# Feed-forward ELU: positive part and exponential both made by ScalarE from PSUM, joined by one VectorE instruction

### Which function is being tuned?

```python
def _encoder_forward(x, Wq, Wk, Wv, Wo, proj, W1, b1, W2, b2, ln1_g, ln1_b, ln2_g, ln2_b):
    ...
    out1 = _layernorm(x + attn_out, ln1_g, ln1_b)
    h = jax.nn.elu(out1 @ W1 + b1)
    ffn_out = h @ W2 + b2
    return _layernorm(out1 + ffn_out, ln2_g, ln2_b)
...
h = _layernorm(x, axis=-1) * (1 + ca) + sa
x = x + ga * _L0_attn_ref(h, ...)
h = _layernorm(x, axis=-1) * (1 + cb) + sb
x = x + gb * _L0_ffn_ref(h, ...)
```

### What was edited?

Before, ScalarE wrote z = pF + b1, VectorE wrote min(z, 0), ScalarE took its exponential in place, and VectorE made max(exp - 1, z). Now ScalarE makes relu(pF + b1) and exp(pF + b1), four instructions of 128x256 each, both straight from PSUM, and VectorE makes min(exp, 1) + relu, which is ELU + 1. The PSUM banks are given back to TensorE with the exponentials' end. The added 1 is taken out ahead: the column sums of W2 are subtracted from b2, which goes into the first norm's shift, and b1 is corrected for that. This needs four one-column matmuls and a small subtraction in the keys stage, and moves the old four matmuls one iteration later.

```diff
--- before.py
+++ after.py
@@ -210,7 +210,7 @@
         made, c_turned, c_kept, c_exp, c_ready = (opening(n) for n in ("made", "c_turned", "c_kept", "c_exp", "c_ready"))
         proj_turned, proj_kept, vec, mod_made, mod_raw, mod_kept = (
             opening(n) for n in ("proj_turned", "proj_kept", "vec", "mod_made", "mod_raw", "mod_kept"))
-        bias_moved = opening("bias_moved")
+        bias_moved, bias_made = opening("bias_moved"), opening("bias_made")
         grouped, high_ready, wk_first, wk_split, kept_dve, kept_act = (opening(n) for n in ("grouped", "high_ready", "wk_first", "wk_split", "kept_dve", "kept_act"))
         block = ctx.enter_context(nc.Block())
         x, mod, ident = w["x"], w["mod"], w["ident"]
@@ -358,6 +358,7 @@
                     V.tensor_scalar(mod[:, :, GAB], gt[:, 0, 0, :], ln2[:, 1:2], None, MUL)
                     V.tensor_scalar(mod[:, :, GB], gt[:, 1, 0, :], 1.0 / WSCALE, None, MUL)
 
+                    dve.wait_ge(bias_made, 1)
                     V.tensor_tensor(w["ln1"][:, 1:2], bias2[:, 0:1], bias2[:, 1:2], ADD)
 
             def maximum(b, q, j, u):
@@ -462,6 +463,9 @@
                     keep("vO2", heads_out("vO2"))
                 if b == BIAS:
                     dve.wait_ge(bias_moved, 1)
+                    V.tensor_tensor(bias2[:, 0:1], bias2[:, 0:1], moved[:, 0:1], SUB).then_inc(bias_made, 1)
+                if b == BIAS + 1:
+                    dve.wait_ge(bias_moved, 2)
                     V.tensor_tensor(w["b1"][:], w["b1"][:], moved, SUB)
                 if inside(b, BATCH):
                     batch_max(b, par)
@@ -709,6 +713,11 @@
                 if b == BIAS:
                     pe.wait_ge(loaded_ffn, 128)
                     for f in range(FC):
+                        last = nc.tensor.matmul(moved[:, 0:1], w["w2"][:, f, :], w["ones"][:, 0:1], start=(f == 0), stop=(f == FC - 1))
+                    last.then_inc(bias_moved, 1)
+                if b == BIAS + 1:
+                    pe.wait_ge(bias_made, 1)
+                    for f in range(FC):
                         last = nc.tensor.matmul(moved[:, f:f + 1], w1[:, f * P:(f + 1) * P], bias2[:, 0:1], start=True, stop=True)
                     last.then_inc(bias_moved, 1)
                 if inside(before, BATCH):
@@ -1203,7 +1212,7 @@
     xn_ready = [t.sem(f"xn_ready{i}") for i in range(3)]
     turned = [t.sem(f"turned{i}") for i in range(3)]
     o1_split, o1_ready, y_ready, h2T_ready = t.sem("o1_split"), t.sem("o1_ready"), t.sem("y_ready"), t.sem("h2T_ready")
-    f1_ready, z_ready, min_ready, e_ready, hid_ready = (t.sem(n) for n in ("f1_ready", "z_ready", "min_ready", "e_ready", "hid_ready"))
+    f1_ready, e_ready, hid_ready = (t.sem(n) for n in ("f1_ready", "e_ready", "hid_ready"))
     x2_ready, y_back, xm_ready, h2_back, h2_ready = (t.sem(n) for n in ("x2_ready", "y_back", "xm_ready", "h2_back", "h2_ready"))
     cov_ready = t.sem("cov_ready")
     w_turned, w_kept = t.sem("w_turned"), t.sem("w_kept")
@@ -1292,16 +1301,11 @@
 
                 dve.wait_ge(e_ready, b + 1)
                 wait_free(dve, x2_ready, b)
-                nc.vector.scalar_tensor_tensor(hid[:, b % 2, :, :], ez[:, b % 2, :, :], -1.0, z[:, b % 2, :, :], ADD, MAX).then_inc(hid_ready, 1)
+                nc.vector.scalar_tensor_tensor(hid[:, b % 2, :, :], ez[:, b % 2, :, :], 1.0, z[:, b % 2, :, :], MIN, ADD).then_inc(hid_ready, 1)
             b = it - SECOND
             if inside(b, BATCH):
                 dve.wait_ge(x2_ready, b + 1)
             gather(1, b)
-            b = it - FIRST
-            if inside(b, BATCH):
-                dve.wait_ge(z_ready, (b + 1) * FC)
-                wait_free(dve, hid_ready, b)
-                nc.vector.tensor_scalar(ez[:, b % 2, :, :], z[:, b % 2, :, :], 0.0, None, MIN).then_inc(min_ready, 1)
             aggregate(1, it - SECOND)
             if it == SECOND:
                 for k in range(2):
@@ -1358,7 +1362,10 @@
                 act.wait_ge(f1_ready, b + 1)
                 wait_free(act, hid_ready, b)
                 for f in range(FC):
-                    nc.scalar.activation(z[:, b % 2, f, :], pF[:, f, :], ACT.Identity, bias=w["b1"][:, f:f + 1]).then_inc(z_ready, 1)
+                    nc.scalar.activation(z[:, b % 2, f, :], pF[:, f, :], ACT.Relu, bias=w["b1"][:, f:f + 1])
+                for f in range(FC):
+                    last = nc.scalar.activation(ez[:, b % 2, f, :], pF[:, f, :], ACT.Exp, bias=w["b1"][:, f:f + 1])
+                last.then_inc(e_ready, 1)
 
         def keep_o1(b):
 
@@ -1392,10 +1399,6 @@
                 act.wait_ge(h2_back, b + 1)
                 wait_free(act, cov_ready, b)
                 nc.scalar.activation(h2[:, b % 2, :, 0:D], pXf[:, 0:JT, :], ACT.Copy).then_inc(h2_ready, 1)
-            b = it - FIRST
-            if inside(b, BATCH):
-                act.wait_ge(min_ready, b + 1)
-                nc.scalar.activation(ez[:, b % 2, :, :], ez[:, b % 2, :, :], ACT.Exp).then_inc(e_ready, 1)
 
             n = it - EXPERTS
             if inside(n, LOCAL_TILES):
@@ -1442,7 +1445,7 @@
                 pe.wait_ge(o1_split, b + 1)
                 if b == 0:
                     pe.wait_ge(queries["q_squared"], 2 * TILES)
-                wait_free(pe, z_ready, b, per=FC, depth=1)
+                wait_free(pe, e_ready, b, depth=1)
                 for f in range(FC):
                     last = passes(nc, pF[:, f, :], [part[:, f * P:(f + 1) * P] for part in w["w1s"]], [part[:, b % 2, :] for part in o1s])
                 last.then_inc(f1_ready, 1)
@@ -1500,7 +1503,7 @@
             n = it - EXPERTS
             if inside(n, LOCAL_TILES):
 
-                pe.wait_ge(z_ready, BATCH * FC)
+                pe.wait_ge(e_ready, BATCH)
                 wait_free(pe, gelu_ready, n, depth=1)
                 for e in range(EB):
                     last = nc.tensor.matmul(pG[:, e, :], w["downT"][:, e, :], w["h2T"][:, n // JT, n % JT * P:(n % JT + 1) * P], start=True, stop=True)
```

### What does the profiler show before the change?

How to read it: one execution, slowest core, us unless ns; L and a number is a source line. 1 busy time by engine, 2 the same in 40 slices (tenths; PEclk the granted TensorE clock), 3 DMA queues, 4 the chain that set the end, 5 groups by cost and what they waited for, 6 DMA issues and landing times. The chain is left out here.

```text
span 681.8 us, 12768 instructions; the slowest of 8 cores (679.7 to 681.8 us)
## 1 busy us (share of the span) xinstructions
PE 593.5 (87%) x4079; PEld 463.5 (68%) x4079; DVE 526.4 (77%) x1490; ACT 379.2 (56%) x733; POOL 463.2 (68%) x563
## 2 busy tenths in 40 slices
PE   5999899999997799999999999789999977827577
PEld 5765556565644588778877788678888866405567
DVE  3778877777753888888888888977988864589964
ACT  3675667676753556565565665547777743123331
POOL 3367675767641889999999999943788642257770
PEclk9999999999998799999999999989999999555656
DMA  8300000000002110111240121000000000000000
GB/s 223 81 2 1 2 0 2 2 0 1 2 0 67 32 32 32 32 43 52 54 150 33 32 62 33 1 1 1 1 1 1 1 2 1 0 1 1 5 5 9
DMA packets 12577, 17.12 MB, mean 25 GB/s; under 512 B 2096, under 2 KB 9184, under 8 KB 12384
## 3 DMA queue, kind: packets, MB, share of 16 engines
q1 hardware_dynamic: 12512, 16.32, 8.4%
HBM read 15.92 MB, written 0.33 MB: 24 GB/s over the span
## 5 line engine op out<-in xcount | busy, mean ns | idle before, releaser
L1017 POOL TENSOR_TENSOR qry_weigh<-qry_qf,qry_ksb 128x512 f32<-128x512 f32 x64 | 96.7, 1511 | 0.2 <-POOL qry_wsum L1021 0.2
L1061 ACT ACTIVATE qry_qf<-qry_qf 128x512 f32<-128x512 f32 x64 | 40.2, 628 | 84.2 <-DVE qry_qf L951 84.1
L523 POOL TENSOR_TENSOR key_half<-key_sq 128x256 f32<-128x256 f32 x64 | 46.8, 732 | 57.6 <-ACT key_sq L762 57.6
L1166 PEld LDWEIGHTS mid_O<-w_G,qry_qnT 128*128 128x128 f32 x512 | 62.6, 194 | 4.8 <-ACT qry_qnT L1085 2.0
L1021 POOL TENSOR_TENSOR qry_wsum<-qry_weigh 128x256 f32<-128x256 f32 x64 | 60.7, 949 | 6.5 <-DVE qry_den L958 1.5
L1166 PE MATMUL mid_O<-w_G,qry_qnT 128*128 128x128 f32 x512 | 63.4, 277 | 1.5 <-ACT qry_qnT L1085 1.5
L658 PE MATMUL key_pG<-key_arg,w_h 128*128 128x512 f32 x128 | 61.7, 607 | 1.7 <-ACT key_arg L768 1.7
L1009 POOL TENSOR_TENSOR qry_shift<-qry_sq 128x256 f32<-128x256 f32 x64 | 46.9, 732 | 22.9 <-ACT qry_sq L1055 11.9
L369 DVE TENSOR_REDUCE key_rmax<-key_pD 128x1 f32<-128x512 f32 x64 | 43.9, 685 | 18.1 <-PE key_pD L91 18.1
L963 DVE SCALAR_TENSOR_TENSOR qry_qn<-qry_qf,qry_den 128x1024 f32<-128x1024 f32 x32 | 52.1, 1628 | 1.1
L386 DVE TENSOR_TENSOR key_arg<-key_pD,key_diag 128x512 f32<-128x512 f32 x64 | 44.3, 692 | 2.2
(11 more groups left out here) (311 smaller groups left out, 1763.0 us busy)
## 6 DMA issues: line engine op xcount, KB each, us to landing
qry_ksb<-ks_rows SPq DMA_DIRECT2D x16, 512.0 KB, 4.2
w_wq<-in_L_ffn_w_q SPq DMA_DIRECT2D x1, 1024.0 KB, 11.6
w_x<-in_L_attn_x SPq DMA_DIRECT2D x1, 768.0 KB, 10.2
w_G<-in_L_attn_Wk SPq DMA_DIRECT2D x1, 512.0 KB, 3.5
w_G<-in_L_attn_Wq SPq DMA_DIRECT2D x1, 512.0 KB, 7.6
w_G<-in_L_attn_Wv SPq DMA_DIRECT2D x1, 512.0 KB, 10.1
w_G<-in_L_attn_Wo SPq DMA_DIRECT2D x1, 512.0 KB, 10.6
w_down<-in_L_ffn_down_embed SPq DMA_DIRECT2D x1, 512.0 KB, 10.4
```

The source lines that it names most:

```text
L523: nc.gpsimd.tensor_tensor(half[:, u, :, :], heads[:, :, 0:DH // 2], heads[:, :, DH // 2:DH], ADD).then_inc(sq_halved, 1)
L1017: nc.gpsimd.tensor_tensor(weigh[:, cols], qf[:, n % 3, cols], ksb[:, b % 2, cols], MUL).then_inc(weighed, 1)
L1166: last = nc.tensor.matmul(pO[:, 0, 0:D], qnT[:, p, :], kv[:, b, p, :], start=(p == 0), stop=(p == PAIRS - 1))
```

### How fast was the old version?

| | before |
|---|---|
| time, median of 3 (us) | 687.6 (687.5 to 687.62) |
| profiled execution: its own time, span of its slowest core (us) | 683.72, 681.8 |
| spans of all cores (us) | 679.7 to 681.8 |
| granted TensorE clock, mean, by core | 0.917 to 0.924 |
| busy: PE, DVE, ACT, POOL (us) | 593.5, 526.4, 379.2, 463.2 |
| feed-forward stage: first and last start of `keep_z` (us) | 455.1, 541.2 |

### What was expected?

The prediction took a ring of split, first matmul, `keep_z` and `keep_o1` to bound the feed-forward stage. 13 us for its iterations, about 1 back at the last batch and 0.5 for keys summed to +13: 701 us, range 694 to 709.

### What happened to the run time?

Change in run time: +2.6%.

| | before | after |
|---|---|---|
| time, median (us) | 687.55 | 704.3 (703.53 to 704.98) |
| ratio after to before | | 1.0265, 95% interval 1.0236 to 1.0294 |
| profiled execution: its own time, span of its slowest core (us) | 683.72, 681.8 | 704.26, 702.5 |
| median span of the cores of each die (us) | 680.3, 680.7 | 696.0, 700.0 |
| busy: PE, DVE, ACT, POOL (us) | 593.5, 526.4, 379.2, 463.2 | 600.7, 517.6, 387.9, 450.7 |

The account below looks back on a forecast made before the run.

Parts of the forecast that it names:

- the new ring: Feed-forward iteration: four exponentials between `keep_z` and `keep_o1` add about 1.45 us, making 7.3 us, estimated 6.8 after savings.
- the old one: Feed-forward iteration before: split, first matmul, `keep_z`, `keep_o1` and split again set the pace at 5.85 us.
- what comes back: GpSimd's split may run at 0.73 us, not 1.50; TensorE's other steps then bind, for an estimated 6.8 us iteration.
- 13 or 14 iterations: Feed-forward iterations with this order: together they cost 13 us at 0.95 us each, 20 us at 1.45.
- VectorE's min counted for nothing: Feed-forward stage: the change takes 0.82 us of min from VectorE per batch, which isn't in the pace-setting ring.
- strongest way to the other side: Feed-forward: VectorE's order sets pace, TensorE binds next at 5.3 us, 16 iterations save 0.4 each: 681 us; faster: chance 0.05.
- The shorter chain at the last batch: End of the feed-forward stage: the last batch's shorter chain gives back about 1 us, an estimate.
- the extra small matmuls and the subtraction in the keys stage: Keys stage: the small matmuls cost 0.5 us, an estimate.

### Why was the prediction right on the new ring, wrong on the old one and short at the start?

**The main cause.** The change put the exponentials into a ring of dependences that closes in each feed-forward iteration: GpSimd's split of the normalised rows, TensorE's first matmul, ScalarE's copy out of PSUM, ScalarE's eviction of the next batch's rows, and the split again. ScalarE runs in program order; the four exponentials (1.43 us) now stand between the copy and the eviction, and this ring sets the pace of the changed kernel. The old exponential of 1.06 us was outside it: it ran while TensorE made its first matmul. The steady iteration went from 5.85 to 6.78 us. With these four instructions moved behind the next three evictions, and nothing else, it was 6.24 us and the time 8.3 us less (704.3 to 696.0). In two kernels without VectorE's min that differ only in where one exponential of 1.06 us from SBUF stands, the iteration was 5.50 us with it at the end of ScalarE's iteration, and 6.41 us with it between the copy and the eviction (679.3 and 693.0 us).

**What set the pace before: wrong.** The prediction said that this same ring set it, at 5.85 us, since each link starts where the one before ends. But its split took 1.50 us where 0.73 would do, and the other 0.77 us were spent held up behind VectorE's last ELU step. Early in the stage, with a split of 0.73 us, the interval was 5.06 us. The 5.85 us are those of another ring that the prediction didn't look for: the split, GpSimd's four small steps for the norms, VectorE's normalised rows, its statistics and its last ELU step, and behind that the end of the next split, from 509.04 to 514.91 us with no gap over 0.1.

**The new ring and its size: right.** The prediction had 7.3 us with the exponentials added to 5.85, and 6.8 us after what comes back, since the split may run at 0.73 us and TensorE's other steps ahead of the matmul would bind. Measured: 6.78 us, the split at 0.72 or 0.73 us in all 16 batches, and the first matmul at 517.29 behind TensorE's turn of the gated rows (`yT`), not at the split's end (516.96). The sum is 5.85, and 1.43 for the exponentials, less the 0.77 of the held split, and 0.27 for the later turn. The 6.8 stood as an estimate without its terms, so that it came out to 0.02 us is in part luck.

**What the ring costs in sum: nearly right.** 13 or 14 iterations at 0.95 us were to make 13 us. Thirteen intervals behind the first two cost 13.4 us, but unevenly: 0.85 to 0.94 in the middle, where the split had been held up before; 1.2 to 1.5 for the three ahead of them and the last one, where it had less to give back; and 0.41 for the last but one, of 6.36 us before.

**The first two intervals: missed.** The prediction counted only the 13 or 14 iterations in which ScalarE runs the copy ahead of the eviction, and gave those ahead of them no cost. But TensorE waits there for the PSUM banks, and they come back with the exponentials: it waited 1.87 us for them where it had waited 0.41. Behind such waits it also ran part of the passes at the clock's lower level, 0.21 us apart in place of 0.12. The two intervals cost 3.5 to 5.2 us by core, 4.4 in the mean. With one exponential from SBUF in the same order, so that the banks come back with z, both were those of before to 0.03 us on every core. They are what the prediction's 701 us lacks against 704.3.

**VectorE's min counted for nothing: wrong for the kernel before.** In the changed kernel VectorE's last ELU step is over (515.03) before the split begins (516.23), so VectorE's work is beside the new ring. But in the kernel before the min wasn't free. With only the min left out, the exponential at its old place, the kernel took 679.3 us (ratio 0.99, 0.9867 to 0.9932), and the iteration went from 5.85 to 5.50 us. The min had held up a small GpSimd step in the second ring, 0.65 us in place of 0.21. The prediction's strongest way to the other side said that VectorE's work set the pace, that TensorE would bind next at 5.3 us, and that the time would be 681 (its own 5.85 less 5.3 is 0.55 us an iteration and not the 0.4 that it took, which makes 679). That is close to what the change's first half, the min taken out, does alone; its second half, where the exponentials were put, turned it into a loss.

**The two small terms.** The shorter chain at the last batch was to give back about 1 us: from the last copy's start to the last batch's turn of the gated rows it is 16.81 us before and 15.90 after, 0.91 less, of which 0.5 is left in the mean of the cores at the end. 0.5 us was said for the extra small matmuls and the subtraction in the keys stage. On the median of the eight cores the first copy out of `pF` starts at 452.8 us before and at 452.6 after, with 451.8 to 455.1 and 451.8 to 456.2 over the cores, so it isn't seen.

### What carries over to other kernels?

In a software-pipelined loop, write down the ring that closes in one iteration, with its links start to start, before moving work between engines. An instruction that ran in a gap beside the ring may cost nothing, and costs its whole length, less what the ring had to spare, once it stands between two links of the same in-order engine. Compare each link with its shortest time elsewhere in the trace: a link that is longer than that (here the split, 1.50 against 0.73 us) is waiting for something, and the ring that sets the pace runs through what it waits for. And when a PSUM bank gets a second reader, price the later release where TensorE has least else to do, not only in the steady state.

### What did the runs show of the hardware?

- GpSimd's split of 128x256 took 0.73 us alone and 1.14 or 1.50 us where it started behind VectorE's 128x1024 instruction with two SBUF inputs; it ended 0.58 and 0.59 us behind the end of that instruction in the two kernels.
- A GpSimd step of 128x2 took 0.21 or 0.22 us alone and 0.65 us where it started during VectorE's min of 128x1024 from SBUF to SBUF; it ended 0.08 us behind the min's end.
- A wait of TensorE of 1.87 us, behind another of 0.74, was followed on four cores by passes at the lower of its two levels (0.21 us apart in place of 0.12, granted clock 0.83 or 0.84 in 460 to 470). On the other four the first such wait was followed by passes at the full clock, and the second by slow ones. With a wait of 0.41 us at the same place the clock was 1.00. With a wait of 2.26 us in an iteration the granted clock was 0.91 over 20 us.
- Relu, exponential and identity of 128x256 from PSUM follow each other at the same distance, four in 1.43 to 1.44 us.
